# Experts: gates multiply the tokens ahead of the up projection, made two units ahead, with the norms spread over two units

### Which function is being tuned?

```python
gate_logits = x @ gate_w + gate_b
topk_vals, topk_idx = jax.lax.top_k(gate_logits, 2)
topk_w = jax.nn.softmax(topk_vals, axis=-1)
h = jax.nn.relu(jnp.einsum('bsh,ehf->bsef', x, w1) + b1)      # 16 experts, 64 -> 128
expert_out = jnp.einsum('bsef,efh->bseh', h, w2) + b2          # 128 -> 64
sel = jnp.take_along_axis(expert_out, topk_idx[:, :, :, None], axis=2)
y = x + jnp.sum(topk_w[..., None] * sel, axis=2)
ffn = (y - mean(y)) / jnp.sqrt(var(y) + EPS) * gamma + beta
out = _layernorm(x + ffn)
```

### What was edited?

Since a gate is never negative, the gate moves ahead of the relu: the tokens are multiplied by it, then go up, through a plain relu on ScalarE, and down. The bias b1 goes into the up weights: they are centred over their 64 inputs and b1/64 is added, and the product is (x + 1) * gate. The spread gates come from DRAM: the gates are transposed, stored there, and read back broadcast to 64 partitions per image, in four groups of four experts. Gates are made for unit n+2. The multiplied tokens and the hidden values have four buffers, the sum bank two. TensorE takes two ups, then two downs. The second norm of a unit is finished in the unit after the next.

```diff
 # TensorE
-        def spread_gate(n, s, e):
-            pe.wait_ge(S["gbs"], n * NE + e)
-            for img in range(2):
-                m = mm(ps[:, GB + img, :], sel[lo:lo + PARTS * NE, P * e:P * e + P], gts[s][lo:lo + PARTS * NE, :], ...)
...
         def output_biases(n, s):
-            for k in range(3):
-                mm(ps[:, Y, :], b2p[:, k, :], gts[s], start=(k == 0), stop=False)
+            for t in range(QT):
+                mm(ps[:, Y + s, P * t:P * t + P], b2m[:, t, :], gts[s], start=(t == 0), stop=False)
...
         def up(n, s, e):
             pe.wait_ge(S["rel"], past(n * NE + e - 1))
+            pe.wait_ge(S["xg"], n * NE + e + 1)
...
+        pe.wait_ge(S["dg"], 1)                      # set-up
+        for k in range(NE * FF // CH):
+            mm(ps[:, k, :], K("centre"), stage[:, CH * k:CH * k + CH], start=True, stop=False)
+            mm(ps[:, k, :], K("ones")[:, 0:P], diag[:, CH * k:CH * k + CH], start=False, stop=True)
...
+            for e in range(0, NE, 2):
+                for k in (e + 2, e + 3):
+                    up(n, s, k)          # or up(n + 1, o, k - NE)
                 if e == 0:
                     output_biases(n, s)
                 down(n, s, e)
+                down(n, s, e + 1)
 # ScalarE
-            act.wait_ge(S["gb"], n * NE + e + 1)
-            A(images(gbs[e % 2]), ps[:, GB:GB + 2, :], ACT.Copy)
+            act.wait_ge(S["hid"], n * NE + e + 1)
+            act.wait_ge(S["y"], past(n * NE + e + 1 - RX))
+            A(images(hid[:, at:at + 2 * UT]), ps[:, b:b + 2, :], ACT.Relu)
 # VectorE
-            V.scalar_tensor_tensor(images(hid[e % 2]), ps[:, at:at + 2, :], nb1[:, e:e + 1], images(gbs[e % 2]), ALU.max, ALU.mult)
+            dve.wait_ge(S[f"gin{e // GE}"], 32 * n + 32)
+            dve.wait_ge(S["hid"], past(n * NE + e + 1 - RX))
+            V.scalar_tensor_tensor(xg[:, at:at + UT], hs[s], 1.0, gx[:, e * UT:(e + 1) * UT], ALU.add, ALU.mult)
...
 # SyncE
+        def put_gates(g, s):
+            sp.wait_ge(S["gts"], g + 1)
+            sp.wait_ge(S["xg"], past((g - 1) * NE))
+            sp.dma_start(gates_dram[s]..., gts[s]).then_inc(S["gput"], 16)
+        def spread_gates(g, s, k):
+            if k == 0:
+                sp.wait_ge(S["gput"], 16 * g + 16)
+            sp.wait_ge(S["xg"], past((g - 1) * NE + GE * k + GE))
+            for m in range(2):
+                src = gates_dram[s, m, GE * k * UT:GE * (k + 1) * UT]
+                sp.dma_start(gx[64 * m:64 * m + 64, GE * k * UT:...], src.unsqueeze(0).broadcast_to([64, GE * UT]))
```

More of the change, by code:

```diff
@@ L1586, in experts @@
     GR = 2 * NE
[L1587 to L1591, removed]
+    GE = 4
+    NGRP = NE // GE
+    HID, Y, GL, M = 0, 4, 6, 7
+    RX = 4
+    S = Sems(nc, ctx, "mo", "mw mwn w2c dg vm vs_ b2s b2n b2c b2m b2z"
+             " hs hl hb lgp lg m1 e1 p1 q1 b1 l2 m2 e2 p2 q2 b2 dd ex s1 w1 w2 g1 g2 g gtp gts"
+             " xg hid rel y ev fat fht sqa va ra na ga ha sz mz xz sqz vz rz o st0 st1 held gput gin0 gin1 gin2 gin3")
     def sb(name, cols, dt=F32):
@@ L1598, in one @@
         return ctx.enter_context(nc.sbuf_tensor("mo_" + name, [P, cols], dt))
[L1600 to L1606, removed]
+    w2c, mw, mwn = one("w2c", NE * C), one("mw", NE), one("mwn", NE)
+    diag = one("diag", NE * FF)
+    b2s, b2c = one("b2s", 2), one("b2c", C)
+    b2m = ctx.enter_context(nc.sbuf_tensor("mo_b2m", [P, QT, P], F32))
+    hs, hb, fs, hl = sb("hs", UT), sb("hb", UT), one("fs", UT), one("hl", UT)
+    lg, e1, p1, b1, l2, e2, p2, b2, g1, g2, gate, gts = (sb(n, NT * NE) for n in "lg e1 p1 b1 l2 e2 p2 b2 g1 g2 gate gts".split())
     m1, q1, m2, q2, dd, ex, s1, v1, v2 = (sb(n, NT) for n in "m1 q1 m2 q2 dd ex s1 v1 v2".split())
-    g3 = sb("g3", NT * GS, BF16)
-    gts = sb("gts", UT, BF16)
-    hid, gbs = sb("hid", 2 * UT), sb("gbs", 2 * UT)
+    gx = one("gx", NE * UT)
+    xg = one("xg", RX * UT)
+    hid = one("hid", RX * 2 * UT)
     xc, sq, ya, yb = sb("xc", UT), sb("sq", UT), sb("ya", UT), sb("yb", UT)
     sm, mn, vs, rs = (sb(n, NT) for n in "sm mn vs rs".split())
+    gates_dram = nc.dram_tensor("mo_gates", (2, 2, NE * UT), F32, kind="Internal").ap()
     ps = psum
@@ L1629, in images, with by_expert, by_tile @@
         return v.rearrange("p (m k) -> p m k", m=2)
[L1631 to L1637, removed]
+    def by_expert(v):
+        return v.rearrange("p (m e t) -> p t m e", m=2, e=NE)
+    def by_tile(v):
+        return v.rearrange("p (t m e) -> p t m e", t=QT, m=2)
     out_v = out.rearrange("(u j m) (t p) c -> u p j t m c", j=U, m=2, p=P)
@@ L1642, in sweep @@
     def sweep(eng, body):
-        for s in (0, 1):
-            body(0, s, first=(s == 0))
-        with eng.Fori(1, NU // 2 - 1) as i:
+        for i in (0, 1):
+            for s in (0, 1):
+                body(i, s, sums=(i + s > 0), finish=(i > 0))
+        with eng.Fori(2, NU // 2 - 1) as i:
             for s in (0, 1):
@@ L1649, in sweep, with store @@
         for s in (0, 1):
-            body(NU // 2 - 1, s, last=(s == 1))
+            body(NU // 2 - 1, s, gates=False, following=(s == 0))
     @block.sync
     def _(sp):
-        def store(i, s):
+        def store(i, s, n):
             src = yb[s].rearrange("p (j t m c) -> p j t m c", j=U, t=2, m=2)
-            sp.wait_ge(S["o"], 2 * i + s + 1)
+            sp.wait_ge(S["o"], n + 1).then_inc(S["held"], 1)
             for j in range(U):
                 for m in range(2):
-                    sp.dma_start(out_v[bass.ds(2 * i + s, 1), :, j, :, m, :].rearrange("a p t c -> (a p) t c"), src[:, j, :, m, :])\
+                    sp.dma_start(out_v[bass.ds(n, 1), :, j, :, m, :].rearrange("a p t c -> (a p) t c"), src[:, j, :, m, :])\
@@ L1660, in store @@
                       .then_inc(S[f"st{s}"], 16)
[L1662 to L1666, removed]
+        def put_gates(g, s):
+            sp.wait_ge(S["gts"], g + 1).then_inc(S["held"], 1)
+            sp.wait_ge(S["xg"], past((g - 1) * NE)).then_inc(S["held"], 1)
+            sp.dma_start(gates_dram[s].rearrange("m (e k) -> (m e k)", e=NE).rearrange("(r k) -> r k", k=P), gts[s]).then_inc(S["gput"], 16)
@@ new lines, in spread_gates @@
+        def spread_gates(g, s, k):
+            if k == 0:
+                sp.wait_ge(S["gput"], 16 * g + 16).then_inc(S["held"], 1)
+            sp.wait_ge(S["xg"], past((g - 1) * NE + GE * k + GE)).then_inc(S["held"], 1)
+            for m in range(2):
+                src = gates_dram[s, m, GE * k * UT:GE * (k + 1) * UT]
+                sp.dma_start(gx[64 * m:64 * m + 64, GE * k * UT:GE * (k + 1) * UT], src.unsqueeze(0).broadcast_to([64, GE * UT]))\
+                  .then_inc(S[f"gin{k}"], 16)
@@ new lines, in _, with body @@
+        put_gates(0, 0)
+        for k in range(NGRP):
+            spread_gates(0, 0, k)
+        put_gates(1, 1)
+        spread_gates(1, 1, 0)
+        def body(i, s, sums=True, finish=True, gates=True, following=True):
+            n = 2 * i + s
+            if following:
+                spread_gates(n + 1, 1 - s, 1)
+                spread_gates(n + 1, 1 - s, 2)
+            if finish:
+                store(i - 1, s, n - 2)
+            if following:
+                spread_gates(n + 1, 1 - s, 3)
+            if gates:
+                put_gates(n + 2, s)
+                spread_gates(n + 2, s, 0)
@@ L1667, in _ @@
+        sweep(sp, body)
+        store(NU // 2 - 1, 0, NU - 2)
+        store(NU // 2 - 1, 1, NU - 1)
         sp.wait_ge(S["st0"], 16 * 2 * U * (NU // 2))
@@ L1674, in logits, with output_biases @@
         def logits(g, s):
[L1675 removed]
+            pe.wait_ge(S["hl"], g + 1)
             pe.wait_ge(S["gts"], past(g))
             for t in range(QT):
[L1678 removed]
+                m = mm(ps[:, GL, GR * t:GR * t + GR], hl[:, P * t:P * t + P], W("mo_gate"), start=True, stop=True)
             m.then_inc(S["lgp"], 1)
         def turn_gates(g, s):
[L1682 to L1701 removed]
+            pe.wait_ge(S["g"], g + 1)
+            nc.tensor.transpose(ps[:, GL, P:2 * P], gate[s], K("ident")).then_inc(S["gtp"], 1)
+        def output_biases(n, s):
+            pe.wait_ge(S["ev"], past(n - 1))
+            pe.wait_ge(S["gts"], n + 1)
+            for t in range(QT):
+                mm(ps[:, Y + s, P * t:P * t + P], b2m[:, t, :], gts[s], start=(t == 0), stop=False)
         def up(n, s, e):
[L1704 to L1705 removed]
             pe.wait_ge(S["rel"], past(n * NE + e - 1))
+            pe.wait_ge(S["xg"], n * NE + e + 1)
+            at = (e % RX) * UT
             for img in range(2):
                 lo = 64 * img
[L1709 removed]
+                m = mm(ps[:, HID + 2 * (e % 2) + img, :], stage[lo:lo + 64, FF * e:FF * e + FF], xg[lo:lo + 64, at:at + UT], start=True, stop=True)
             m.then_inc(S["hid"], 1)
@@ L1731, in turn_tokens, with body @@
             m.then_inc(S["fht"], 1)
-        pe.wait_ge(S["w2c"], 1)
[L1734 to L1746, removed]
+        logits(0, 0)
+        pe.wait_ge(S["dg"], 1)
+        for k in range(NE * FF // CH):
```

(225 more changed lines are left out.)

52 lines of the change are left out of this document (7 added, 45 removed).

### Where does the old version spend its time?

How to read it: one execution, slowest core, us unless ns; L and a number is a source line. 1 busy time by engine, 2 the same in 40 slices (tenths; PEclk the granted TensorE clock), 3 DMA queues, 4 the chain that set the end, 5 groups by cost and what they waited for, 6 DMA issues and landing times. The chain is left out here.

```text
span 2374.7 us, 40518 instructions
## 1 busy us (share of the span) xinstructions
PE 2014.5 (85%) x12862; PEld 974.4 (41%) x12862; DVE 1707.7 (72%) x3753; ACT 1385.4 (58%) x2587; POOL 634.7 (27%) x759
## 2 busy tenths in 40 slices
PE   6998888888988888887776778877699999999997
PEld 2333333333335555654444555555322222232222
DVE  2897877877884565557998575576567777777775
ACT  4665545545636777766776656665445555555553
POOL 5997877877950000000000100100000000000000
PEclk9999989999997899988999789987799999999999
DMA  5787866876850000000000100000000000000000
GB/s 197 228 230 212 217 196 195 226 208 191 231 139 1 1 0 0 0 0 1 0 0 0 27 1 0 0 0 0 0 1 5 10 5 9 4 9 4 9 5 14
DMA packets 77256, 152.98 MB, mean 64 GB/s; under 512 B 25680, under 2 KB 27728, under 8 KB 72784
## 3 DMA queue, kind: packets, MB, share of 16 engines
q1 hardware_dynamic: 77136, 151.30, 22.5%
HBM read 138.69 MB, written 12.58 MB: 64 GB/s over the span
## 5 line engine op out<-in xcount | busy, mean ns | idle before, releaser
L1928 DVE SCALAR_TENSOR_TENSOR mo_hid<-psum,mo_nb,mo_gbs 128x1024 f32<-128x1024 f32 x256 | 328.1, 1282 | 138.2 <-ACT mo_gbs L1797 97.1
L1797 ACT ACTIVATE mo_gbs<-psum 128x1024 f32<-128x1024 f32 x256 | 261.1, 1020 | 226.4 <-PE psum L1700 226.4
L257 PE MATMUL psum<-tok_x,tok_wkc 64*64 64x256 f32 x2048 | 284.3, 397 | 60.6 <-DVE tok_zp L704 45.8
L257 PE MATMUL psum<-tok_x,tok_wvc 64*64 64x256 f32 x2048 | 283.5, 397 | 3.8 <-DVE tok_zp L704 3.7
L1715 PE MATMUL psum<-mo_hid,mo_w2c 128*64 128x512 f32 x1024 | 276.6, 618 | 7.4 <-DVE mo_hid L1928 5.3
L1449 POOL TENSOR_TENSOR ho_mr<-ho_vps,ho_tab 128x256 f32<-128x256 f32 x32 | 23.3, 728 | 924.9 <-ACT ho_vps L1398 924.8
L1709 PE MATMUL psum<-mo_hs,mo_stage 64*128 64x512 f32 x1024 | 264.1, 594 | 0.3 <-DVE mo_dsel L1983 0.3
L257 PEld LDWEIGHTS psum<-tok_x,tok_wkc 64*64 64x64 f32 x2048 | 129.7, 135 | 273.0 <-issue 233.2
L689 DVE TENSOR_TENSOR tok_kq<-psum,tok_qs 128x512 f32<-128x512 f32 x256 | 174.6, 682 | 87.6 <-PE psum L257 87.4
L381 POOL TENSOR_TENSOR tok_zh<-tok_zp 128x256 f32<-128x256 f32 x256 | 199.0, 778 | 20.8 <-DVE tok_zp L704 20.5
L1855 POOL TENSOR_TENSOR mo_ya<-mo_ya,weights_sb 128x512 f32<-128x512 f32 x16 | 20.6, 1285 | 638.1 <-DVE mo_ya L1943 638.1
(11 more groups left out here) (299 smaller groups left out, 4323.3 us busy)
## 6 DMA issues: line engine op xcount, KB each, us to landing
tok_wide<-tok_shared SPq DMA_DIRECT2D x256, 256.0 KB, 6.8
tok_x<-x SPq DMA_DIRECT2D x32, 1024.0 KB, 8.2
tok_x<-x SPq DMA_DIRECT2D x64, 512.0 KB, 5.4
tok_shared<-tok_share SPq DMA_DIRECT2D x32, 256.0 KB, 4.2
out<-mo_yb SPq DMA_DIRECT2D x64, 64.0 KB, 1.6
weights_sb<-weights_in SPq DMA_DIRECT2D x1, 1789.0 KB, 8.9
consts_sb<-consts SPq DMA_DIRECT2D x1, 1042.0 KB, 5.1
mo_stage<-experts_up SPq DMA_DIRECT2D x2, 512.0 KB, 6.5
```

Of the source, the lines that this page charges most:

```text
L257: return nc.tensor.matmul(out, lhsT, rhs, start=start, stop=stop, **kw)
L1797: A(images(gbs[e % 2]), ps[:, GB:GB + 2, :], ACT.Copy).then_inc(S["gbs"], 1)
L1928: V.scalar_tensor_tensor(images(hid[e % 2]), ps[:, at:at + 2, :], nb1[:, e:e + 1], images(gbs[e % 2]), ALU.max, ALU.mult)\
```

### How long did it take before?

| | |
|---|---|
| median of three runs | 2380.2 us |
| the profiled execution: its time, its span | 2376.47 us, 2374.7 us |
| granted TensorE clock over the span | 0.936 |
| busy, whole span: TensorE, VectorE, ScalarE, GpSimd | 2014.5, 1707.7, 1385.4, 634.7 us |
| expert phase | from about 1704.9 us to the end |
| the 256 gated products (L1928): first and last start | 1725.9 us, 2357.2 us |
| data moved over the span | 152.98 MB |

### What was expected?

The prediction took TensorE to bound the expert phase, the last 670 us. Spread 59 us plus pairs and gate path 11, minus 4 for set-up and end, made 66 us less: 2314 us, range 2288 to 2348.

### Did it help?

Change in run time: -3.6%.

The kernel after takes 2293.84 us (median of four runs, 2284.35 to 2295.93) against 2378.7 us for the kernel before (2373.73 to 2381.22): ratio 0.9642, 95% interval 0.9622 to 0.9663, 85 us less. The profiled execution has a span of 2294.1 us where it was 2374.7.

A forecast was written before the change was run, and what follows sets the result against it.

The forecast's parts named there:

- That TensorE binds, and the direction: Expert phase, 2000 to 2100 us: TensorE busy 97.08 us at clock 1.00; kernel faster by over 0.3% with chance 0.92.
- The sizes named for the other engines: Expert phase: VectorE's 512-element product like the 692 ns subtraction; ScalarE keeps 1020 ns per expert, for the relu.
- The spread matmul: TensorE, each expert's turn: the spread delays the rest by 0.23 us; removing 256 takes 59 us off the path.
- Pairs and the shorter gate path: Expert units: half the up/down alternations and no gate round trip through two engines; 0.7 us a unit together, 11 us.
- Set-up and end: Centring the up weights and gates through memory in set-up, one more norm at the end: 4 us given back together.
- The gates through memory, the strongest way to a slower kernel: Gate copies at half rate, 42 us a unit; VectorE waits, phase grows 40 us, to 2420 us; slower: chance 0.05.

### Why was the prediction right in size, and where its steps failed?

The forecast was 2314 us (2288 to 2348); measured were 2293.8. On TensorE each expert has an up matmul (64 inputs to 128) and a down matmul (128 to 64), and in the kernel before also a short "spread" that copies its gate to all partitions; a unit is 512 columns of tokens, with 16 experts. The main cause of the gain is TensorE's own time per expert, which fell from 2.19 to 1.90 us at the same granted clock of 1.00, and it has two halves: the spread is gone, and ups and downs come in pairs instead of one by one. With both undone in the new kernel, and nothing else, it took 2367.6 us: these two make 74 of the 85 us.

The medians of different sessions are good to a few us, since the untouched phases ahead of the experts ended anywhere from 1700.8 to 1708.5 us. Where a size "by the trace" is given, it leaves those phases and the set-up out.

- **That TensorE binds, and the direction.** Right. It was 97% busy in the phase and is 99.7% busy after. The sizes named for the other engines held too: VectorE's product takes 690 ns (692 said), ScalarE's relu 1022 ns (1020 said).
- **The spread matmul, priced at 59 us (256 times its 0.23 us from start to start).** Wrong in size. Put back alone into the new kernel it cost 36 us (2330.1 us; 41 by the trace); taken out of the old kernel for 15 of 16 experts it gave 16 us (2359.6 us; 54 were expected), since an expert's step fell by only 0.12 us there and longer waits took part of that back; with ups and downs one by one in the new kernel it is worth 29 us (2367.6 against 2338.5; 31 by the trace). The step that failed is taking the distance to the next start as the price. The up behind a spread took 0.96 us, behind a down 1.06: in the old trace the up's weights were loaded right behind the spread's, while that short matmul ran. The spread made up for 0.10 us of its own 0.23.
- **Pairs and the shorter gate path, priced together at 11 us.** Wrong in size, the largest miss. Pairing alone is worth 45 us (2338.5 us with the order undone; 50 by the trace), and 38 us with the spreads in place (2367.6 against 2330.1). A further matmul of the same kind takes 0.86 us; in strict alternation a down takes 1.01 and an up 1.06, 0.35 us more for the two changes of kind. Pairs halve the changes: 0.35 / 2 = 0.18 us per expert, 45 us over 256. In the traces the new kind's weights were loaded only at the change, and inside a pair while matmuls ran; that this is the reason is read from them and not tested by a run. The old trace had a sign of it, the 0.76 us for which the weight loader stood idle ahead of the downs; the prediction did not read the loader's rows.
- **Waits.** Of 39.7 us per old unit, 16 experts at 2.19 (35.0) and 3.3 us of other matmuls (biases 0.8, logits 1.0, three turns 1.5) explain 38.3; 1.3 us were waits. After, at most 0.1 us is left. With both matmul edits undone the new kernel's unit is 38.9 us, 0.8 below the old, and its last unit and end are 2.5 us shorter: all the rest of the change (buffers, gates made earlier and sent through memory, VectorE's smaller product, spread norms) gives about 14 us over the phase, and the longer set-up eats most of it (2367.6 us is 0.9962 of before). Which of these gives the 14 us is open.
- **Set-up and end, priced at 4 us.** Set-up grew by 11.5 us, from 23.3 to 34.9: the matmuls that centre the up weights stood in TensorE's queue ahead of the second unit's gate logits, and VectorE sat idle 9.4 us for those. No run changed the set-up. The end grew by nothing.
- **The gates through memory, the strongest way to a slower kernel.** It did not happen. The pieces are eight of 512 KB a unit, not sixteen of 256; they landed in 6.4 us each, overlapped to 130 GB/s, and VectorE waited for them 0.8 us in all.
- **The place of the norms** had no term of its own. With VectorE over 40% idle it matters all the same: with both norms pressed back into one unit, gates otherwise as in the new kernel, it took 2332.4 us, and with the gates turned later too 2327.4 us. In the first, late gates made TensorE wait 2.06 us a unit, and for 3.8 us behind the wait its granted clock was 0.55; in the second ScalarE's queue stood, TensorE waited 1.84 us for it, and the clock behind was 0.54. How much a better placement of those norms would win back is open.

The sum, by the trace, from the start of the expert phase to the end: 31.5 us for the spread (its price while ups and downs alternate) and 49.9 for the pairs, 81 for both; 14.4 for the rest; 11.5 lost in the set-up: together 84 us. The forecast had 59 for the spread, too much; 11 for the pairs and the shorter waits, where 64 came; and 4 instead of 11.5 for set-up and end. That the total came near is luck: the errors cancel in part.

The page "TensorE: Matmul & The Clock Gate" of the Trainium skill, section "Part 3: Packing small matmuls — row/col tiling", states that TensorE pulls a weight load ahead of running matmuls when it goes to a row group that does not conflict or to the background buffer. The trace agrees that loads run ahead: those of an up behind a spread or behind an up, and those of a down behind a down, came while matmuls ran. The same section's list says that loads overlap only where the row group differs; two downs, both on all 128 rows, overlapped here at 0.86 us a step, and by that list they would not have. The measurement decides: in these traces the load came late where the kind of tile changed, with the loader idle for 0.76 to 0.81 us ahead of it.

### What carries over to other kernels?

Price a matmul that is to go by the step of its neighbours with and without it, not by the distance to the next start: it may hide the next weight load. Look at the weight loader's idle time ahead of each group; where tiles of different shapes alternate on TensorE, put two of a shape together, if the buffers let the other engines follow. When TensorE binds, other engines' idle share does not make their order free: one late answer in an in-order queue cost a wait of 2.06 us here, and then 1.5 us more for the two ups behind it at a lower clock.

### What did the runs show of the hardware?

- Going from 64 by 128 to 128 by 64 tiles of the array and back costs 0.35 us for the two changes (1.06 + 1.01 us in alternation, against 0.86 us for each further matmul of the same kind).
- A bf16 matmul of 48 rows in front of an fp32 up costs 0.12 us net in alternating order (2.19 against 2.07 us per expert) and 0.17 us in pairs (4.13 against 3.79 us per two), where its start-to-start distance is 0.23.
- Behind a gap of 2.06 us eight records of up took 3.47 us instead of 1.99: the granted clock was 0.55 over the next 3.8 us and then 1.00 again. A gapless phase held 1.00, and so did the kernel before with its gaps of up to 0.6 us.
- Broadcast reads of 512 KB into 64 partitions at 130 GB/s ran beside a TensorE that stayed 99.7% busy.
